# A layer with a state-space mixer, an MLP and a low-rank expert mixture on eight cores: two pairs of tokens in place of one chunk of four in the heads

### What does this kernel compute?

```python
def _ssm_heads(u, A, Bm, Cm, Dm):      # 16 heads, n = 128, T = 2048 tokens
    def step(h, ut):
        h = einsum('hij,hbj->hbi', A, h) + einsum('hij,hbj->hbi', Bm, ut)
        y = einsum('hij,hbj->hbi', Cm, h) + einsum('hij,hbj->hbi', Dm, ut)
        return (h, y)
    _, ys = jax.lax.scan(step, h0, uT)
...
    h = _layernorm(x, ln1_w, ln1_b)
    h = h @ in_w + in_b
    y = _ssm_heads(h, A, Bm, Cm, Dm)
    y = y @ out_w + out_b
    x = x + y
    m = _layernorm(x, ln2_w, ln2_b)
    m = gelu(m @ w1 + b1) @ w2 + b2
    return x + m
...
    xn = _layernorm(x)
    x = x + attn_ref(xn, ...) + ffn_ref(xn, ...)    # ffn_ref: the top 2 of 8 experts of rank 128
```

### What was edited?

A chunk of four tokens is split into two pairs. The step `w` comes in two parts: the first sums the inputs 0 and 1 of each chunk and is copied as `first2`, the second sums the inputs 2 and 3 and adds A squared times `first2`. A new step `mid` makes the state between the pairs: A squared times `Pb` on TensorE, plus `first2` on VectorE. The outputs 0 and 1 are made from the state `Pb`, the outputs 2 and 3 from `mids`, each from at most two inputs; their order is now 1, 0, 3, 2. Two matrices for the inputs (`kb`) and three with C (`cab`) are left of four and five, the steps `pb` and `pd` are gone, and `pe` is one step for two heads. The steps get other slots and costs in `ssm_order`.

```diff
@@ -148,7 +151,9 @@
 
     for h in range(NH):
         b = 12 * (h - 1)
-        put(b, 0.88, "w", h)
+        put(b - 1, 0.44, "w", h, 0)
+        put(b, 0.66, "w", h, 1)
+        put(12 * h + 2, 0.22, "mid", h)
         put(b + 2, 0.2, "sc", h, 0)
         for k in range(7):
             put(b + 3 + k, 0.07, "sc", h, k + 1)
@@ -159,18 +164,13 @@
         lv = [b + 3 + 2 * l for l in range(10)] if i else [-22 + l for l in range(10)]
         for l in range(10):
             put(lv[l], 0.24, "pm", i, l)
-        ex = [b + 6, b + 8, b + 8, b + 10, b + 12, b + 14, b + 16] if i else [
-            -20, -18, -17, -19, -16, -15, -14]
+        ex = [b + 4, b + 8, b + 10] if i else [-21, -19, -17]
         put(ex[0], 0.24, "pa", i)
-        put(ex[3], 0.24, "pc", i)
-        put(ex[1], 0.17, "pb", i, 0)
-        put(ex[2], 0.17, "pb", i, 1)
-        put(ex[4], 0.24, "pd", i)
-        put(ex[5], 0.3, "pe", i, 0)
-        put(ex[6], 0.3, "pe", i, 1)
+        put(ex[1], 0.24, "pc", i)
+        put(ex[2], 0.36, "pe", i)
     for h in range(NH):
         for n in range(4):
-            put(12 * h + 1 + 3 * n, 0.22 * (5 - n), "y", h, 3 - n)
+            put(12 * h + 1 + 3 * n, (0.66, 0.44)[n % 2], "y", h, Y_ORDER[n])
     keys = sorted(slots)
     lo, hi = 0.0, 3.0
     for _ in range(40):
...
@@ -431,8 +431,15 @@
 
     def kb(h):
 
-        c = 4096 + (h % 6) * 512 if h % 6 < 4 else 18432 + (h % 6 - 4) * 512
+        c = 4096 + (h % 6) * 256
+        return pool1[:, c:c + 256]
+
+    def first2(h):
+
+        c = 18432 + (h % 2) * 512
         return pool1[:, c:c + 512]
+
+    mids = pool1[:, 5632:6144]
 
     def wbuf(h):
         c = 19456 + (h % 2) * 512
...
@@ -930,57 +937,60 @@
                                      start=True, stop=True)
                 k.then_inc(s["p_pp"], 1)
             elif st[0] == "pa":
-                e.wait_ge(s["a_pp"], a_pp[("pm", i, 0)])
+                e.wait_ge(s[f"mt{i % 2}"], 32 * (i // 2 + 1))
                 for j, h in enumerate(pair):
-                    e.matmul(ps[:, j * 128:j * 128 + 128], blk(h, 0), blk(h, 5),
+                    e.matmul(ps[:, j * 128:j * 128 + 128], blk(h, 0), cab(h, 0),
                              start=True, stop=True)
                 for j, h in enumerate(pair):
-                    k = e.matmul(ps[:, 256 + j * 128:384 + j * 128], blk(h, 0), cab(h, 0),
+                    k = e.matmul(ps[:, 256 + j * 128:384 + j * 128], blk(h, 1), blk(h, 4),
                                  start=True, stop=True)
                 k.then_inc(s["p_pp"], 1)
-            elif st[0] == "pb":
-                h = pair[st[2]]
-                e.wait_ge(s["v_pp"], v_pp[("pa", i)])
-                e.matmul(ps[:, 0:384], blk(h, 1), blk(h, 4, 3), start=True, stop=True
-                         ).then_inc(s["p_pp"], 1)
             elif st[0] == "pc":
-                e.wait_ge(s["v_pp"], v_pp[("pa", i)])
+                e.wait_ge(s["a_pp"], a_pp[("pm", i, 2)])
                 for j, h in enumerate(pair):
-                    k = e.matmul(ps[:, j * 256:j * 256 + 256], blk(h, 20), cab(h, 0, 2),
-                                 start=True, stop=True)
-                k.then_inc(s["p_pp"], 1)
-            elif st[0] == "pd":
-                e.wait_ge(s["a_pp"], max(a_pp[("pc", i)], a_pp[("pm", i, 2)]))
-                for j, h in enumerate(pair):
-                    e.matmul(ps[:, j * 128:j * 128 + 128], blk(h, 21), blk(h, 8),
+                    e.matmul(ps[:, j * 128:j * 128 + 128], blk(h, 20), cab(h, 0),
                              start=True, stop=True)
                 for j, h in enumerate(pair):
-                    k = e.matmul(ps[:, 256 + j * 128:384 + j * 128], blk(h, 20), cab(h, 2),
+                    k = e.matmul(ps[:, 256 + j * 128:384 + j * 128], blk(h, 21), blk(h, 8),
                                  start=True, stop=True)
                 k.then_inc(s["p_pp"], 1)
             elif st[0] == "pe":
-                h = pair[st[2]]
-                e.wait_ge(s["a_pp"], a_pp[("pc", i)])
-                e.matmul(ps[:, 0:128], ident_b[:, :], blk(h, 3), start=True, stop=False)
-                e.matmul(ps[:, 0:128], blk(h, 1), cab(h, 0), start=False, stop=True)
-                e.matmul(ps[:, 128:512], blk(h, 1), cab(h, 1, 3), start=True, stop=True
-                         ).then_inc(s["p_pp"], 1)
+                e.wait_ge(s["v_pp"], v_pp[("pa", i)])
+                for j, h in enumerate(pair):
+                    c = j * 256
+                    e.matmul(ps[:, c:c + 128], ident_b[:, :], blk(h, 3), start=True, stop=False)
+                    e.matmul(ps[:, c:c + 128], blk(h, 1), cab(h, 0), start=False, stop=True)
+                    k = e.matmul(ps[:, c + 128:c + 256], blk(h, 1), cab(h, 1),
+                                 start=True, stop=True)
+                k.then_inc(s["p_pp"], 1)
             elif st[0] == "w":
+                h, second = st[1:]
+                if not second:
+                    e.wait_ge(s["v_pp"], v_pp[("pa", h // 2)])
+                    e.wait_ge(s["a_pp"], a_pp[("pm", h // 2, 0)])
+                    if h >= 8:
+                        e.wait_ge(s["a_u"], in_units(h + 1))
+                    if h >= 2:
+                        e.wait_ge(s["v_m"], h - 1)
+                if h or second:
+                    e.wait_ge(s["a_w"], 2 * h + second)
+                e.matmul(wps, blk(h, 17), Br(h, 2 * second), start=True, stop=False)
+                k = e.matmul(wps, blk(h, 2), Br(h, 2 * second + 1), start=False,
+                             stop=not second)
+                if second:
+                    k = e.matmul(wps, blk(h, 5), first2(h), start=False, stop=True)
+                k.then_inc(s["p_w"], 1)
+            elif st[0] == "mid":
                 h = st[1]
-                e.wait_ge(s["v_pp"], v_pp[("pb", h // 2, 1)])
-                if h >= 8:
-                    e.wait_ge(s["a_u"], in_units(h + 1))
-                if h > 0:
-                    e.wait_ge(s["a_w"], h)
-                for r in range(4):
-                    k = e.matmul(wps, blk(h, (19, 18, 17, 2)[r]), Br(h, r),
-                                 start=(r == 0), stop=(r == 3))
-                k.then_inc(s["p_w"], 1)
+                e.wait_ge(s["a_w"], 2 * min(h + 2, NH))
+                e.wait_ge(s["v_sc"], o_sc[(h, 8)] + 1)
+                e.matmul(wps, blk(h, 5), Pb(h, 1, 64, 576), start=True, stop=True
+                         ).then_inc(s["p_m"], 1)
             elif st[0] == "sc":
                 h, j = st[1:]
                 if j == 0:
-                    e.wait_ge(s["a_w"], h + 1)
-                    prepared(("pd", h // 2))
+                    e.wait_ge(s["a_w"], 2 * h + 2)
+                    prepared(("pc", h // 2))
                     if h > 0:
                         e.wait_ge(s["v_sc"], o_sc[(h - 1, 8)] + 1)
                     for q in range(3):
@@ -1004,18 +1014,20 @@
                 k.then_inc(s["p_sc"], 1)
             elif st[0] == "y":
                 h, r = st[1:]
-                if r == 3:
+                n = Y_ORDER.index(r)
+                if n == 0:
                     e.wait_ge(s["v_sc"], o_sc[(h, 8)] + 1)
-                    prepared(("pe", h // 2, 1))
-                if r % 2 and 2 * h + (r == 1) > 0:
-                    e.wait_ge(s["v_y"], 2 * h + (r == 1))
-                elif r % 2 == 0 and 2 * h + (r == 0) > 0:
-                    e.wait_ge(s["a_y"], 2 * h + (r == 0))
-                for j in range(r + 1):
+                    prepared(("pe", h // 2))
+                    e.wait_ge(s["a_pp"], a_pp[("pc", h // 2)])
+                elif n == 2:
+                    e.wait_ge(s["v_m"], h + 1)
+                if 2 * h + n // 2 > 0:
+                    e.wait_ge(s["v_y" if r % 2 else "a_y"], 2 * h + n // 2)
+                for j in range(r % 2 + 1):
                     e.matmul(yps(r), kb(h)[:, j * 128:j * 128 + 128],
                              Br(h, r - j), start=(j == 0), stop=False)
-                e.matmul(yps(r), cab(h, r + 1), Pb(h, 1, 64, 576), start=False, stop=True
-                         ).then_inc(s["p_y"], 1)
+                e.matmul(yps(r), cab(h, r % 2 + 1), mids if r >= 2 else Pb(h, 1, 64, 576),
+                         start=False, stop=True).then_inc(s["p_y"], 1)
             elif st[0] == "pre":
                 pre(st[1])
             elif st[0] == "inm":
...
@@ -1324,15 +1336,20 @@
         for st in SSM:
             if st in o_pp:
                 i, ps = st[1], ppps(o_pp[st])
-                if st[0] in ("pa", "pb", "pe"):
+                if st[0] in ("pa", "pe"):
                     e.wait_ge(s["p_pp"], o_pp[st] + 1)
             if st[0] == "pa":
-                e.tensor_copy(bpair(i, 6), ps[:, 0:256]).then_inc(s["v_pp"], 1)
-                e.tensor_copy(cpair(i, 1), ps[:, 256:512]).then_inc(s["v_pp"], 1)
-            elif st[0] == "pb":
-                e.tensor_copy(blk(2 * i + st[2], 17, 3), ps[:, 0:384]).then_inc(s["v_pp"], 1)
```

(51 more changed lines are left out.)

### Where does the old version spend its time?

How to read it: one execution, slowest core, us unless ns; L and a number is a source line. 1 busy time by engine, 2 the same in 40 slices (tenths; PEclk the granted TensorE clock), 3 DMA queues, 4 the chain that set the end, 5 groups by cost and what they waited for, 6 DMA issues and landing times.

```text
span 2427.1 us, 35174 instructions; the slowest of 8 cores (2419.8 to 2427.1 us)
## 1 busy us (share of the span) xinstructions
PE 2378.2 (98%) x12280; PEld 1120.4 (46%) x12280; DVE 1315.7 (54%) x2097; ACT 550.0 (23%) x783; POOL 199.0 (8%) x344
## 2 busy tenths in 40 slices
PE   5999999999999999999999999999999999999998
PEld 3545555544444444444444444444444444444444
DVE  6503333426558845655655555575665555565566
ACT  4523332201114232023013013103202302301300
POOL 0000000000000100000000010000000000010100
PEclk9999999999999999999999999999999999999999
DMA  8602224352223644544444544769964544444488
GB/s 222 150 6 47 32 38 79 76 142 44 35 44 73 152 99 87 89 88 88 89 88 86 90 87 88 160 145 196 189 135 87 87 87 87 87 87 87 87 183 217
DMA packets 118618, 245.19 MB, mean 101 GB/s; under 512 B 12841, under 2 KB 55849, under 8 KB 115890
## 3 DMA queue, kind: packets, MB, share of 16 engines
q0 software_dynamic: 61472, 162.59, 39.4%
q1 hardware_dynamic: 56978, 80.35, 11.2%
HBM read 376.07 MB, written 29.40 MB: 167 GB/s over the span
## 4 chain that ended last, share of the span: by engine, by line
PE 95%; DMA 3%; issue 1%; DVE 1%; ACT 0%; DVEq 0%; POOL 0%; SPq 0%; ACTq 0%; POOLq 0%
PE pt_a L1196 50%; PE pt_b L1196 13%; PE pt_a L899 5%; PE pt_a L1060 5%; PE pt_b L1060 5%; PE pt_b L1029 5%; PE pt_b L1044 4%; PE pt_a L1083 2%; PE pt_b L1083 2%; PE pt_a L1015 1%; DMA pool<-x 1%; DMA bufA<-w_p 1%; PE pt_b L976 1%; PE pt_b L1123 1%; DMA pool<-wb_p 1%
## 5 line engine op out<-in xcount | busy, mean ns | idle before, releaser
L1496 DVE TENSOR_TENSOR bufA<-pt_a,bufA 128x512 bf16<-128x512 f32 (+1 forms) x480 | 331.9, 692 | 438.7 <-PE pt_a L1196 435.7
L1196 PE MATMUL pt_a<-bufB,pool 128*128 128x512 bf16 x2248 | 507.2, 379 | 0.1
L1196 PE MATMUL pt_a<-pool 128*128 128x512 bf16 x1536 | 347.7, 379 | 0.6 <-DVE bufA L1496 0.6
L1196 PEld LDWEIGHTS pt_a<-bufB,pool 128*128 128x128 bf16 x2248 | 219.4, 98 | 262.8 <-issue 0.5
L1686 ACT ACTIVATE bufA<-pt_a 128x512 f32<-128x512 f32 x160 | 95.6, 597 | 820.1 <-PE pt_a L1196 820.1
L1196 PE MATMUL pt_a<-bufB,bufA 128*128 128x512 bf16 x1080 | 245.7, 379 | 0.0
L1196 PEld LDWEIGHTS pt_a<-pool 128*128 128x128 bf16 x1536 | 149.5, 98 | 178.1 <-issue 1.1
L1689 ACT ACTIVATE pool<-bufA,b_c 128x512 bf16<-128x512 f32 x192 | 138.8, 723 | 310.7 <-DVE bufA L1496 310.6
L1496 DVE TENSOR_TENSOR bufA<-pt_b,bufA 128x512 bf16<-128x512 f32 (+1 forms) x160 | 110.7, 692 | 149.3 <-PE pt_b L1196 149.0
L1196 PE MATMUL pt_a<-pool,bufA 128*128 128x512 bf16 x768 | 173.6, 379 | 0.0
L825 POOL DMA_DIRECT2D pool<-w_p x168 | 90.1, 540 | 931.1 <-PE pt_a L1196 925.5
(11 more groups left out here) (198 smaller groups left out, 2380.3 us busy)
## 6 DMA issues: line engine op xcount, KB each, us to landing
pool<-w_p POOLq DMA_DIRECT2D x172, 512.0 KB, 7.4
bufA<-w_p POOLq DMA_DIRECT2D x84, 512.0 KB, 7.5
pool<-x SPq DMA_DIRECT2D x16, 1024.0 KB, 9.0
pool<-in_w_p POOLq DMA_DIRECT2D x16, 512.0 KB, 7.9
pool<-out_w_p POOLq DMA_DIRECT2D x16, 512.0 KB, 5.3
bufA<-x SPq DMA_DIRECT2D x32, 256.0 KB, 5.6
out<-bufA SPq DMA_DIRECT2D x32, 256.0 KB, 4.9
bufB<-x SPq DMA_DIRECT2D x32, 256.0 KB, 11.7
```

Source lines behind the costliest of these rows:

```text
L1196: i = e.matmul(bank(u, x), wblk(u, b)[:, k * 128:(k + 1) * 128], X_(name, k) if up else H_(name, k), start=(k == 0 and j in (0, 1, 3)), st ...
L1496: e.tensor_tensor(out, bank(u, x), other, ALU.add).then_inc(s["v_rd"], 1)
```

### How long did it take before?

| what | value |
|---|---|
| time, median of 3 runs | 2429.59 us (2429.53 to 2692.43) |
| profiled execution, its own time | 2428.67 us |
| its span on the slowest core | 2427.1 us |
| spans of the 8 cores | 2419.8 to 2427.1 us |
| granted TensorE clock, as a share of full speed | 0.997 to 0.999 |
| TensorE busy | 2378.2 us (98%) |
| VectorE busy | 1315.7 us (54%) |
| ScalarE busy | 550.0 us (23%) |
| mean of ScalarE's 16 copies of `w`, 128x512 from PSUM | 0.598 us |
| mean of VectorE's 32 multiplications of the experts, 128x512 from PSUM | 0.690 us |
| share of TensorE in the chain that ended last | 95% |

### Did it help?

About level: a run takes 0.22% less time than it did.

The kernel with the change takes 2424.31 us (median of 20 runs) against 2429.72 us before (20 runs). The ratio is 0.9978, with a 95% interval of 0.9972 to 0.9985: 5.4 us faster by the medians, where 11.6 us had been forecast (2418 against 2429.6 us).

What follows compares the result with a forecast made beforehand. TensorE was taken to bound the stage of the heads. Savings of 7.0 and 6.1 us, together 13.1 us, less 1 to 2 us of new waits, gave 2418 us, range 2411 to 2426 us.

Steps and rivals of the forecast that it cites:

- TensorE bounds the stage: Stage of the heads, about 190 to 517 us: TensorE busy 198.28 of 200 us, so dropped work shortens the end.
- 7.0 + 6.1 = 13.1 us: TensorE, heads' stage: two fewer 512-column matmuls per head save 7.0 us, cheaper matrices of eight head pairs 6.1 us.
- 1 to 2 us of new waits: Heads' stage: allowance for new hand-overs, the second sum behind ScalarE's 0.6 us copy and VectorE's 0.69 us addition before the scan.
- The other side of the forecast: TensorE, heads' stage: three open hand-overs per head, 0.6 us each, plus 0.5 us at scan start: 37 us, giving 2453 us.

### Why was the prediction right in its direction and wrong in its size?

The kernel became 5.4 us faster, 2424.3 against 2429.7 us; 11.6 us had been forecast, with 2418 us. The time lies inside the range that had been given, 2411 to 2426 us, but the gain is less than half of the forecast one. The main cause of the measured outcome: the change took 12.8 us of columns off TensorE in the stage of the heads, and new waits in the same stage gave more than half of it back: TensorE's time without columns grew by 7.0 us on core 1 and by 7.6 us as the mean of the cores. The largest part, 4.8 us, came from one addition of 0.69 us on VectorE that stood ahead of each head's scan, the chain of nine short steps that TensorE and VectorE hand to each other. With this addition cut from 512 to 8 columns, which leaves part of the work out, the stage fell from 333.4 to 329.3 us; with it left whole but placed behind the scan's first step it fell to 327.6 us; with the other two waits gone as well, to 324.4 us, against 338.6 us before the change.

- **That TensorE bounds the stage, so that dropped work comes off the end: right.** Behind the stage the cores took 1909.8 us before and 1910.0 us after. With the new waits removed, all of the dropped columns were found in the stage's length.
- **What the dropped work is worth, 7.0 + 6.1 = 13.1 us: right within 0.3 us.** It had been worked out from start-to-start times of 0.218, 0.165, 0.111 and 0.058 us for 512, 384, 256 and 128 columns. The columns alone, at 2.4 GHz, fell from 321.8 to 309.0 us, 12.8 us.
- **1 to 2 us of new waits: wrong, they came to 7.0 us net on core 1 and 7.6 us as the mean. This is the term that failed.** The forecast named the very hand-over, an addition of 0.69 us on VectorE ahead of the scan's first step, and then let it pass with two sums over the whole stage: that VectorE drops about as much in copies as it gets, and that filler lies between the steps. Both are true and neither bears on it. In these traces VectorE does its work in the order of the schedule, and the scan hands each step from TensorE to VectorE and back once a slot, the stretch of filler matmuls between two steps. A slot's filler covers about 1.3 us (six matmuls of 512 columns, 1.46 us with the pipeline's tail). A scan step alone takes 0.22 us on TensorE and 0.29 us on VectorE, which fits; with 0.69 us of output copy and 0.69 us of middle state in front it doesn't. At 13 or 14 of the 16 heads the scan's second matmul was ready only when the filler had run out. TensorE lost 1.1 us ahead of these matmuls in all, and 3.9 us behind them: the step behind one started 0.28 us late in the place looked at, as three fulfilled semaphore waits, 105 ns from one to the next, were gone through in the open.
- **What was not seen at all: a late store.** At 490 us VectorE stood for a store of an expert unit, slowed by the weight loads of the output projection; TensorE lost 1.6 to 2.9 us on the various cores, against 1.4 us at most before, and on four of the eight cores the granted clock fell to the lower level right after. With these loads held back, the stage became 3.2 us shorter as the mean and took 330.2 to 330.4 us on every core; 2.4 us of the 3.2 were the wait and 0.8 us the lower clock. By the Trainium skill, "TensorE: Matmul & The Clock Gate", section "What's actually happening", the clock goes to 1.2 GHz when the engine has been idle; the trace agrees on core 7, where TensorE was busy 2.12 us of 4 and the granted clock was 0.72 in the six us behind. But idle time of this size didn't always do it: on core 0 TensorE was busy 1.68 us of the same 4, and the clock stayed at 1.00. Before the change the same store was late too, but where no scan step stood behind it.
- **The last output: 1.1 us, not seen.** The filler ran out ahead of it, so the output projection waited for ScalarE's copy of it. With the last head's last two outputs placed earlier, ahead of ten filler matmuls, this wait was gone.
- **The other side of the forecast, 37 us if all hand-overs of a head stood open for 0.6 us each: it didn't come.** One of the three did, and cost 0.3 us a head (4.8 us in all). The second sum's wait for ScalarE cost 0.3 us in the whole stage.

One of my own theories fell on the way. Moving the middle state one slot later left the stage at 332.0 us, as waits of 7.1 us came up at the scan's third matmul: there the addition stood ahead of that of the scan's second step. It must stand right behind a scan's addition, with the filler of the slot to cover it, and not merely elsewhere. The whole times agree with the stage: with all three waits gone, the mean span of the cores was 16.0 us shorter than before (2412.4 ± 0.8 against 2428.3 ± 0.6 us, three runs against eleven), where the stage was 14.2 us shorter. What stays open is why stalls at the late store of nearly the same length brought the lower clock on some cores and not on others.

### What carries over to other kernels?

When a step is added to an engine that isn't the bottleneck, ask which short chain (here the scan) runs through that engine's queue and how much time one turn of that chain has, not how busy the engine is on the average. Give an order inside the slot: what the chain waits for goes first, the long operation behind it. And when work is taken from a schedule, look at what now meets what: a store that had cost about 1 us cost 3.2 us when it stood ahead of a chain, after all units had moved by a few us.

### What did the hardware show that was not expected?

- A fulfilled semaphore wait costs TensorE's queue 105 ns at the least, from its start to that of the next wait, and is hidden only while the queue has a lead. After a wait that ate the lead, three of them and a weight load put 0.28 us behind a matmul of 0.053 us.
- The wait view of TensorE's matmuls hid this. It showed 1.1 us of "issue" for L934 on core 1 where 3.9 us were lost, as a matmul stands in the trace for 0.379 us where the next one can start after 0.216 us, and time that TensorE stands idle under this difference isn't shown. The view of the weight loads showed it: 0.6 to 8.8 us for the scan's steps (2.8 of it at the late store), and 2.6 to 7.1 us for the step behind it.
- A stall of 2.3 to 2.5 us brought the lower clock on cores 4 to 7, and one of 1.6 to 2.9 us, the longest on core 0, brought none on cores 0 to 3: 334.2 to 334.5 us of stage against 331.8 to 333.2 us. With the middle state behind the scan's first step, stalls of up to 3.6 us brought none on any core.
